# Turned half panels stored in one transfer and sorted when they are loaded again

### What is the reference?

```python
def reference(x, adj):                      # x [2048, 512] f32, adj [2048, 2048] f32
    S = (adj + adj.T) * 0.5
    S = S + eye(2048)
    deg = sum(S, axis=1)
    dinv = where(deg > 0, deg ** -0.5, 0.0)
    M = dinv[:, None] * S * dinv[None, :]
    y = (adj @ M) @ x
    return layernorm(x + y, axis=-1)        # mean and variance over the row, eps 1e-5
```

### What was edited?

A half panel is now 1,024 neighbouring columns, in chunks of 256 (1 KB) a partition, and the tile of a chunk is the inner index of `turned`. The whole half is stored by one transfer of 4 KB a partition, in the order of the partitions that turning left. The order is mended when the sides are loaded: four transfers of 32 partitions each in place of one, each partition gathered from eight pieces of 1 KB. Three halves are turned in the load part (after steps 12, 13 and 14), for which two buffers and the column of step 14 are moved. Pool makes the last of the four low parts of each of the panels 1 to 10.

```diff
--- before.py
+++ after.py
@@ -35,11 +35,12 @@
     PAIRS = NB // 2
 
     KK = [4, 5, 6, 7, 0, 1, 2, 3]
+    EARLY_TURNS = {NB - 4: 1, NB - 3: 1, NB - 2: 1}
     ON_FLY = 5
     B11, T1, T2, T3, T4, B21, B22 = range(7)
 
     TURNED = [m for i in range(PAIRS) for m in (i, i + HK)]
-    HALVES = [10, 3, 2, 3, 2, 3, 2, 3, 2, 2]
+    HALVES = [3, 3, 3, 3, 2, 3, 3, 3, 3, 3]
 
     PRODUCTS = [("a11", B11), ("s1", T1), ("s2", T2), ("s4", B22), ("s3", T3), ("a12", B21), ("a22", T4)]
     RING = 4
@@ -47,11 +48,11 @@
     a_rows = adj.rearrange("(b p) (n c) -> b p n c", p=P, c=P)
     a_cols = adj.rearrange("(k p) (m c) -> m p k c", p=P, c=P)
 
-    a_strips = adj.rearrange("(m q u) (g s c) -> m s q u g c", u=NS, q=S, s=NS, c=P)
+    a_strips = adj.rearrange("(m q u) (e s g) -> m e s q u g", u=NS, q=S, e=2, s=NS)
     x_rows = x.rearrange("(b p) d -> b p d", p=P)
     out_rows = out.rearrange("(b p) d -> b p d", p=P)
-    scratch = nc.dram_tensor("turned_rows", [NB, P, NB, P], F32, kind="Internal").ap()
-    scratch_strips = scratch.rearrange("m (t b) (g s) c -> m s b g t c", b=S, s=NS)
+    scratch = nc.dram_tensor("turned_rows", [NB, 2, P, CB, 2 * P], F32, kind="Internal").ap()
+    scratch_tiles = scratch.rearrange("m e (s b) t g -> m e t b s g", b=S)
 
     ctx = ExitStack()
     with ctx:
@@ -102,8 +103,8 @@
 
 
         SLOT = HK * P * F
-        strips = [at(f"strips{e}", [P, NS, 2, P], F32, early_at + e * SLOT) for e in range(2)]
-        turned = [at(f"turned{e}", [P, 2 * CB, P], F32, early_at + (2 + e) * SLOT) for e in range(2)]
+        strips = [at(f"strips{e}", [P, NS, 2, P], F32, early_at + (1 + e) * SLOT) for e in range(2)]
+        turned = [at(f"turned{e}", [P, CB, 2, P], F32, early_at + (3, 0)[e] * SLOT) for e in range(2)]
         zs_at = early_at + 4 * SLOT
         z_top = at("z_top", [P, D], F32, zs_at)[:]
         z_bot = at("z_bot", [P, D], F32, zs_at + D * F)[:]
@@ -218,6 +219,7 @@
         s_prod = sem("step_multiplied")
         s_hi = sem("rest_hi_ready")
         s_lo = sem("rest_lo_ready")
+        s_lop = sem("rest_last_lo_ready")
         s_mm = sem("rest_panel_done")
         s_strip = [sem(f"strips_loaded{e}") for e in range(2)]
         s_turn = sem("strips_turned")
@@ -272,6 +274,8 @@
             return store[:, k, b0 - 1:b1 - 1]
 
         def col(k, b0, b1):
+            if k == NB - 2:
+                return col_slots[2][:, NB - 5:NB - 4]
             return c0[:, b0:b1] if k == 0 else col_slots[(k - 1) % 3][:, b0 - k - 1:b1 - k - 1]
 
         def chunks_of(k):
@@ -384,15 +388,13 @@
             def load_strips(h):
                 m, e = TURNED[h // 2], h % 2
                 for s in (0, 2, 1, 3):
-                    sp.dma_start(strips[e][S * s:S * s + S], a_strips[m, s, :, :, 2 * e:2 * e + 2]).then_inc(s_strip[e], 16)
+                    sp.dma_start(strips[e][S * s:S * s + S].rearrange("p u g c -> p u (g c)"),
+                                 a_strips[m, e, s]).then_inc(s_strip[e], 16)
 
             def keep_turned(h):
                 m, e = TURNED[h // 2], h % 2
                 sp.wait_ge(s_turn, 2 * h + 2)
-                for s in (0, 2, 1, 3):
-                    for g in range(2):
-                        sp.dma_start(scratch_strips[m, s, :, 2 * e + g],
-                                     turned[e][S * s:S * s + S, CB * g:CB * g + CB]).then_inc(s_kept[e], 16)
+                sp.dma_start(scratch[m, e], turned[e].rearrange("p t g c -> p t (g c)")).then_inc(s_kept[e], 16)
 
             def load_side(i, name):
                 e, (row2, half) = i % 2, (int(name[1]) - 1, int(name[2]) - 1)
@@ -401,7 +403,9 @@
                     sp.wait_ge(s_mm2, 7 * (i - 2) + done)
                     if name in ("a11", "a22"):
                         sp.wait_ge(s_sum, 4 * (i - 2) + 4)
-                sp.dma_start(side_f[e][name], scratch[i + HK * row2, :, HK * half:HK * half + HK]).then_inc(s_raw[name][e], 16)
+                for t in range(CB):
+                    sp.dma_start(side_f[e][name][S * t:S * t + S].rearrange("p (s g) c -> p s (g c)", s=NS),
+                                 scratch_tiles[i + HK * row2, half, t]).then_inc(s_raw[name][e], 16)
 
             def load_x(i):
                 e = i % 2
@@ -417,17 +421,18 @@
             load_first()
             for k in range(1, NB):
                 load_step(k)
-
-            sp.wait_ge(s_tc, chunk_at(NB))
-            for h in range(2):
-                load_strips(h)
+                if k == NB - 3:
+                    sp.wait_ge(s_tc, chunk_at(NB - 4))
+                    load_strips(0)
+                if k == NB - 2:
+                    load_strips(1)
             for h in range(2 * NB):
                 keep_turned(h)
                 if h + 2 < 2 * NB:
                     load_strips(h + 2)
             for e in range(2):
-                sp.wait_ge(s_kept[e], 128 * NB)
-            for name in ("a11", "a21", "a22"):
+                sp.wait_ge(s_kept[e], 16 * NB)
+            for name in ("a21", "a22", "a11"):
                 load_side(0, name)
             sp.wait_ge(s_u8, 1)
             load_side(0, "a12")
@@ -435,7 +440,7 @@
             sp.wait_ge(s_mm, len(REST))
             for i in range(PAIRS):
                 if i + 1 < PAIRS:
-                    for name in ("a11", "a21", "a22", "a12"):
+                    for name in ("a21", "a22", "a11", "a12"):
                         load_side(i + 1, name)
                 if i >= 1:
                     for r in range(2):
@@ -494,6 +499,16 @@
             def half_of(z, h):
                 return z[:, h * H:h * H + H].rearrange("p (a c) -> p a c", c=P)
 
+            def rest_low(n):
+                tiles = slice(NB - CB, NB)
+                pool.wait_ge(s_hi, NC * n + NC)
+                nc.gpsimd.tensor_tensor(store_lo[:, tiles, REST[n] - 1], store[:, tiles, REST[n] - 1],
+                                        hi_of(n)[:, tiles], ALU.subtract).then_inc(s_lop, 1)
+
+            pool.wait_ge(s_cb, main_parts(NB))
+            pool.wait_ge(s_near, NB - 1)
+            rest_low(1)
+            rest_low(2)
             for n in range(len(REST)):
                 c, top, bottom = parts_after(n)
                 if top:
@@ -506,6 +521,10 @@
                     z_difference(c, T2, z_part(c, T3, 1, 1, False)[:, 0], half_of(z_top, 0), ALU.add)
                     pool.wait_ge(s_zd, 4 * c + 3)
                     z_difference(c, T4, half_of(z_bot, 0), z_part(c, T2, 1, 1, False)[:, 0], ALU.subtract)
+                if n == 0:
+                    rest_low(3)
+                elif 2 <= n < len(REST) - 2:
+                    rest_low(n + 2)
 
             def rstd_of(q):
                 j = q % 2
@@ -606,7 +625,10 @@
                     if n == 0 and t == 0:
                         pe.wait_ge(s_mir, MIRRORS)
                     if t % CB == 0:
-                        pe.wait_ge(s_lo, NC * n + t // CB + 1)
+                        if n >= 1 and t == NB - CB:
+                            pe.wait_ge(s_lop, n)
+                        else:
+                            pe.wait_ge(s_lo, NC * n + t // CB + 1 - max(n - 1, 0))
                     last = passes(acc_rest[n % 3], hi_of(n)[:, t], store_lo[:, t, p - 1], u_hi[:, t], u_lo[:, t],
                                   t == 0, t == NB - 1)
                     if n == len(REST) - 1 and t == HK - 1:
@@ -785,7 +807,7 @@
                 if name in SUMS:
                     act.wait_ge(s_sum, 4 * i + SUMS.index(name) + 1)
                 else:
-                    act.wait_ge(s_raw[name][i % 2], 16 * (i // 2 + 1))
+                    act.wait_ge(s_raw[name][i % 2], 64 * (i // 2 + 1))
                 nc.scalar.activation(ring[j % RING], raw_of(j), ACT.Copy).then_inc(s_hi2, 1)
 
             def normalise(q):
@@ -910,7 +932,7 @@
                 nc.vector.scalar_tensor_tensor(u_lo[:, k], u_x[:, k], dinv[:, k:k + 1], u_hi[:, k],
                                                ALU.mult, ALU.subtract).then_inc(s_ul, 1)
 
-            def rest_low(n, cs=range(NC)):
+            def rest_low(n, cs=range(NC - 1)):
                 dve.wait_ge(s_cb, main_parts(REST[0] if n == 0 else NB))
                 dve.wait_ge(s_near, REST[0] if n == 0 else NB - 1)
                 for c in cs:
@@ -942,10 +964,16 @@
                 e = h % 2
                 dve.wait_ge(s_strip[e], 64 * (h // 2 + 1))
                 if h >= 2:
-                    dve.wait_ge(s_kept[e], 128 * (h // 2))
+                    dve.wait_ge(s_kept[e], 16 * (h // 2))
                 for g in range(2):
-                    nc.vector.transpose(turned[e][:, CB * g:CB * g + CB].rearrange("p t (q u) -> p u t q", u=NS),
+                    nc.vector.transpose(turned[e][:, :, g].rearrange("p t (q u) -> p u t q", u=NS),
                                         strips[e][:, :, g].rearrange("p u (t b) -> p u t b", b=S)).then_inc(s_turn, 1)
+
+            turns = list(range(2 * NB))
+
+            def turn_some(n):
+                for _ in range(n):
```

(13 more changed lines are left out.)

### What does the profiler show before the change?

How to read it: one execution, slowest core, us unless ns; L and a number is a source line. 1 busy time by engine, 2 the same in 40 slices (tenths; PEclk the granted TensorE clock), 3 DMA queues, 4 the chain that set the end, 5 groups by cost and what they waited for, 6 DMA issues and landing times.

```text
span 508.1 us, 6892 instructions
## 1 busy us (share of the span) xinstructions
PE 396.9 (78%) x2457; PEld 354.1 (70%) x2457; DVE 315.0 (62%) x524; ACT 171.5 (34%) x254; POOL 95.6 (19%) x152
## 2 busy tenths in 40 slices
PE   8999999990900890649939669268999999999994
PEld 7788888870700680538727558168999999999994
DVE  2778896453422734636645356088898898888953
ACT  2654443235000044212322300152535545445440
POOL 0266563102000022202010100020211202202110
PEclk9999999995865796688959969768999999999999
DMA  8998644046555555556555555760536445444111
GB/s 252 341 347 252 191 135 122 19 126 163 158 160 158 145 155 157 156 153 159 157 153 152 157 156 154 222 269 2 166 125 207 145 146 167 141 165 159 35 43 43
DMA packets 103826, 80.17 MB, mean 158 GB/s; under 512 B 8304, under 2 KB 90096, under 8 KB 103792
## 3 DMA queue, kind: packets, MB, share of 16 engines
q1 hardware_dynamic: 103792, 79.72, 52.7%
HBM read 58.72 MB, written 20.97 MB: 157 GB/s over the span
## 4 chain that ended last, share of the span: by engine, by line
PE 48%; SPq 38%; issue 5%; DMA 4%; DVE 4%; POOL 1%; ACT 0%; POOLq 0%; DVEq 0%; ACTq 0%
SPq L394 23%; SPq L387 15%; PE ps L527 14%; PE ps L529 14%; PE ps L528 14%; PE ps L563 3%; PE ps L571 2%; DMA a<-turned_rows 1%; DMA strips<-adj 1%; DMA store<-adj 1%; PE ps L533 1%; DVE turned L947 1%; DVE s L1034 1%; POOL store L492 1%; PE ps L544 0%
## 5 line engine op out<-in xcount | busy, mean ns | idle before, releaser
L947 DVE STREAM_TRANSPOSE turned<-strips 128x512 f32<-128x512 f32 x64 | 63.9, 1075 | 109.2 <-DMA strips<-adj 109.2
L527 PE MATMUL ps<-u_hi,w_hi 128*128 128x512 f32 x176 | 74.5, 423 | 71.8 <-DVE store_lo L919 71.7
L527 PE MATMUL ps<-store_lo,ring 128*128 128x256 f32 x328 | 93.8, 286 | 2.5 <-DVE xy L1054 2.5
L528 PE MATMUL ps<-store_lo,ring 128*128 128x256 f32 x328 | 93.8, 286 | 0.0
L527 PEld LDWEIGHTS ps<-u_hi,w_hi 128*128 128x128 f32 x176 | 35.7, 203 | 82.0 <-issue 74.9
L529 PE MATMUL ps<-u_hi,store_lo 128*128 128x512 f32 x176 | 72.4, 411 | 0.0
L528 PE MATMUL ps<-u_lo,w_hi 128*128 128x512 f32 x176 | 72.2, 410 | 0.0
L527 PEld LDWEIGHTS ps<-store_lo,ring 128*128 128x128 f32 x328 | 64.0, 195 | 2.6 <-DVE s_r L1041 2.6
L528 PEld LDWEIGHTS ps<-store_lo,ring 128*128 128x128 f32 x328 | 63.9, 195 | 0.0
L789 ACT ACTIVATE ring<-a 128x1024 fp32r<-128x1024 f32 x32 | 33.8, 1058 | 69.2 <-PE ps L529 37.1
L527 PE MATMUL ps<-z_early_r,ring 128*128 128x256 f32 x120 | 34.8, 290 | 13.0 <-DVE a_lo_r L1041 13.0
(11 more groups left out here) (121 smaller groups left out, 837.8 us busy)
## 6 DMA issues: line engine op xcount, KB each, us to landing
strips<-adj SPq DMA_DIRECT2D x128, 128.0 KB, 2.8
turned_rows<-turned SPq DMA_DIRECT2D x256, 64.0 KB, 1.8
a<-turned_rows SPq DMA_DIRECT2D x32, 512.0 KB, 4.5
u_x<-x SPq DMA_DIRECT2D x16, 256.0 KB, 4.5
xy<-x SPq DMA_DIRECT2D x16, 256.0 KB, 3.0
out<-xy SPq DMA_DIRECT2D x16, 256.0 KB, 2.8
lots_s<-adj SPq DMA_DIRECT2D x13, 256.0 KB, 4.2
col_slot<-adj SPq DMA_DIRECT2D x6, 448.0 KB, 7.2
```

What stands on the lines that cost most here:

```text
L527: nc.tensor.matmul(out_, hi, mov_hi, start=first, stop=False, skip_group_check=onto)
L528: nc.tensor.matmul(out_, hi, mov_lo, start=False, stop=False, skip_group_check=onto)
L947: nc.vector.transpose(turned[e][:, CB * g:CB * g + CB].rearrange("p t (q u) -> p u t q", u=NS), strips[e][:, :, g].rearrange("p u (t b) -> ...
```

### How long did it take before?

| | before |
|---|---|
| measured, median of 3 | 508.99 us (508.96 to 510.35) |
| the profiled execution | 509.88 us, its span 508.1 us |
| TensorE busy | 396.9 us (78%) |
| VectorE busy | 315.0 us (62%) |
| ScalarE, Pool busy | 171.5 us (34%), 95.6 us (19%) |
| TensorE's granted clock, mean | 0.897 of full speed |
| HBM | 58.72 MB read, 20.97 MB written |

### What was expected?

SyncE's queue was taken to bound the kernel after the load part, then the loop through one buffer. 509 - 82 saved + 4 given back = 431, less 2 for Pool: 429 us, range 410 to 448.

### Did it help?

The edit saved 17.0% of the run time.

The kernel after takes 422.93 us (median of 4 runs, 422.26 to 423.37) against 509.15 us (4 runs) for the kernel before: a ratio of 0.8301, 95% interval 0.8284 to 0.8319. That is 86 us less. The profiled execution took 423.37 us, its span 421.6 us.

A forecast was written before the change was run, and what follows sets the result against it.

The forecast's parts named there:

- The mechanism: From 110 to 322 us SyncE's queue binds: eight store and four load issues a half, one half every 6.7 us.
- The pace of a half: In the panels after the change: 4.4 to 4.6 us a half, 4.5 used, in place of 6.7.
- a loop: Through one buffer: store issue 0.6, four loads 2.5, landing 2.8, two transposes of 1.075; 8.1 us for two halves.
- three halves into the load part: Three halves move to where DMA is busy only 0.19 to 0.28; the 29 others need 130 us in place of 212.
- Pool's low parts: Ten 0.675 us operations off VectorE, called small; 2 us taken off the forecast.
- the 4 given back: Losses at side loads, early turns and product pairs: 2 to 6 us allowed, 4 used in the sum.
- later first side loads: Ahead of the pairs: from 7 us for three issues to some 10 for twelve.
- a load part held up by the early turns: In the load part: early turns may hold it 1 to 2 us.
- more issues in the pairs: Each product pair of about 20 us gets sixteen side issues in place of four, 10 us of SyncE.
- The strongest way to a slower kernel: Late side loads stall all eight pairs over 10 us each; with early turns blocking the load part, 515 us; slower 0.03.
- TensorE's floor: In the panels, not hit: ten panels of 48 matmuls, 0.23 us apart, need 110 to 120 us.
- should the clock stay at full speed: Case for TensorE once it is fed: the kernel takes 415 us.

### Why was the prediction right?

The prediction was 429 us with a range of 410 to 448; the kernel took 422.93 us, 86 us less than before. The mechanism and the sum were right; the shares of the single changes were not, and their errors went against each other.

**The main cause: the number of transfers that SyncE had to issue.** The prediction held that between the load part and the pairs' products the queue of SyncE sets the pace, with twelve issues for each of 32 halves, 6.7 us a half, and that VectorE's and TensorE's waits there follow from it. That was right. The kernel after the change with each half stored by eight transfers again, all else kept, took 486.5 us, 63.5 us more, and VectorE waited 95.4 us for strips in place of 32.4. The rival is that larger pieces made the transfers fast. With pieces of 512 B both ways and the few issues kept, the kernel took 429.2 us, 6.2 us more, though it moved 114,032 packets, more than before the change (103,792). And the new transfers alone, in the old order of work, took 433.5 us: 75 of the 86 us. TensorE's wait for low parts, 84.8 us before, is 6.7 us after.

The Trainium skill has a rule near this one, for another reason: in "DMA: Bandwidth & Descriptors", section "Rules for kernel authors", it advises against two transfers to disjoint halves of the partitions, since both use the same 16 engines, and for one transfer over all 128. The trace agrees with the advice, and the price it shows lies in the issuing: the eight stores of a half kept the queue for 4.0 us in the kernel before (115.63 to 119.63 us), one store of the whole half keeps it for 0.33 us.

**The pace of a half.** The prediction added up a loop: store issue 0.6, four load issues 2.5, landing 2.8, two transposes 2.15, which is 8.1 us for two halves, and took 4.5 us a half with VectorE's low parts in between. Measured are 4.33 us (the store of the fourth half issued at 108.66 us, that of the last at 229.92). The terms were off singly and one makes up for the other: the store's issue takes 0.33 us, the strips land after 3.3 us. This view of the kernel after (start us, us, what) shows the loop, in which no one engine is busy all the time. L397 is the store's issue, L391 a load's, L969 the transposes, L941 and L945 the low parts of the next panel and of z. The first line gives the chain from 174 to 200 us as shares, and TensorE is not in it:

```profile
by line: DMA strips<-adj 27.2%; DVE turned L969 16.9%; SPq L391 14.7%; issue 14.4%; DVE store_lo L941 14.3%; DVE store_lo L945 10.9%; SPq L397 2.5%
...
189.11 0.33 SPq L397
...
189.48 0.57 SPq L391
...
191.56 3.37 DMA strips<-adj
...
196.80 1.86 DVE store_lo L941 x3
198.66 1.30 DVE store_lo L945 x2
```

The whole comes out 6 us under the forecast, most of it from here: 29 halves at 4.33 in place of 4.5 us are 4.9 us.

**What the smaller parts bring.** The prediction moved three halves into the load part, which by its pace of 4.5 us is 13.5 us, and took 2 us for Pool's low parts. Without the early turns the kernel took 430.9 us, so these are worth 8.0 us; with all low parts on VectorE it took 426.8 us, so Pool's are worth about 3.9, on runs that spread over 2.8 us. The two add up to 11.9 us, and the difference between the transfers alone and the whole change is 10.6 us, 5 less than the prediction's 15.5. For the transfers alone its terms give 64 us (212 us less 32 halves at 4.5, less the 4 given back), and they brought 75. One share was 5 us too large and the other 11 too small, so that the sum is only 6 us off is in part luck.

With eight stores a half, all the rest of the change still brought 508.7 - 486.5 = 22.2 us. The first store is issued 21 us earlier there (87.9 in place of 109.2 us), since the first strips are loaded in the load part, and a queue that is the limit keeps that lead. Some 4 us more come from its pace (6.5 us a half in place of 6.7), and nearly 3 are given back behind the last store.

**What is given back.** The prediction allowed 4 us for later first side loads, a load part held up by the early turns, and more issues in the pairs. The size was about right, 3.3 us measured, and all of it lies in the first of the three. The load part isn't held: its last product with u starts at 111.4 us in place of 111.7. The pairs' products take 174.2 us before and after, with sixteen side issues a pair in place of four. The way from the last store of a half to the first product grew from 14.2 to 17.5 us: the store lands after 2.6 us in place of 1.8, the side loads that the chain waits for take 9.0 us from their first issue to the landing in place of 7.9, and the rest lies behind them. The strongest way to a slower kernel, side loads that arrive late in every pair, didn't come about at all. In all seven kernels that were run, the end follows the last store (us in the profiled execution):

| kernel | last store issued | first product | end |
|---|---|---|---|
| before | 319.7 | 333.9 | 508.1 |
| after | 229.9 | 247.4 | 421.6 |
| after, eight stores a half | 294.0 | 310.8 | 484.9 |
| after, pieces of 512 B | 236.2 | 254.6 | 427.3 |
| new transfers alone | 239.3 | 257.3 | 430.0 |
| after, no early turns | 237.3 | 254.7 | 429.0 |
| after, all low parts on VectorE | 232.8 | 250.3 | 424.3 |

**TensorE's floor.** The prediction said that TensorE's own work doesn't limit the panels (ten of them need 110 to 120 us), and put the time at 415 us should the clock stay at full speed. The clock did recover: over the panels it is granted at 0.97 in place of 0.79, and yet the time is 8 us above 415. The rows of the panels, before and after (length, busy us and count of PE, PEld, DVE, ACT, POOL, clock, DMA share, GB/s):

```profile
110.50:317.00 206.50, 121.71 (x480) 97.12 (x479) 99.51 (x130) 42.98 (x78) 20.33 (x28) 0.79 0.59 155
...
113.00:230.00 117.00, 110.33 (x469) 89.47 (x468) 86.61 (x109) 43.28 (x78) 33.66 (x37) 0.97 0.74 239
```

TensorE is busy 110 of 117 us. That looks like a floor, and it is near: ten panels of 48 matmuls at the 0.227 us between two starts at full clock are 109 us, and from the first to the last they take 119. But the way to the end leads over the last store of a half. The first product starts 14.9 us after the last panel's last tile in the kernel after and 9.0 us after it with the new transfers alone, but 17.5 and 18.0 us after the last store. And with three more halves in the stretch (no early turns) the end moved by 7.4 us together with the last store; had TensorE alone set the pace, they would have cost next to nothing. The Trainium skill, in "TensorE: Matmul & The Clock Gate", section "Part 1: The HAM clock gate (the "warmup" mystery)", describes the clock as gated down by default and released by activity. The trace agrees: in the kernel before the granted clock is 0.63 from 140 to 155 us, where TensorE runs no matmul at all, and 0.98 from 300 to 320 us, where it is always busy. So feeding TensorE gave it the faster of its two levels (2.4 GHz in place of 1.2) for most of the panels as well. That is the small part of what they gained. By the rows above 480 matmuls took 0.254 us each before and 0.235 after, some 9 us in all, an estimate; the wait for low parts, over the panels and ahead of the first of them, shrank by 78 us.

### What carries over to other kernels?

When one queue's issues follow each other without a gap in the chain of waits, count issues and not bytes: merge transfers so that each spans all partitions, even if the data then lies in an awkward order, and mend the order at a later load for which the queue has time. Start such a queue's work in an earlier stage that leaves it and the DMA engines idle; that was worth more while the queue was the limit (its first store 21 us earlier) than after it (8 us). A TensorE that is busy 94% may still not be what the end waits for: follow the chain of waits back from the next stage's first instruction, take a little work out of the loop that it leads through or put it in, and see whether the time moves.

### What did the runs show of the hardware?

- In these runs the time of an issue on SyncE's queue went with the form of the transfer and hardly with its bytes (medians): 0.43 to 0.45 us for a store of 64 KB over 32 partitions, 0.33 us for one of 512 KB over 128 partitions in 4 KB pieces, 0.56 us for the same 512 KB in 512 B pieces, 0.60 us for a load of 128 KB of strips in 1 KB pieces and 0.67 us in 512 B pieces, but 0.43 us for a load of 128 KB from scratch.
- Pieces of 512 B cost DMA time, if little here: 228 GB/s at a DMA share of 0.82 against 239 GB/s at 0.74, that is 278 against 323 GB/s while busy, an estimate from the two.
